# Two weight blocks multiplied with x before it is normalised, and corrected afterwards

## The diff under test

The first two weight blocks are multiplied with x itself as it lands, in the same pass over the groups as the sums for the statistics. The rows' sums of these blocks (a product of the weights with the column of 1/4096, scaled by -4096) come from 64 matmuls of one column, in the middle of chunk 1. VectorE then corrects each of the four products in PSUM: it adds the mean times the weights' sum and multiplies by the inverse deviation. u is made afterwards and serves from block 2 on. The order of loads changes: half blocks of both weights go ahead of x blocks 1 and 3, and the x of chunks 2 and 3 is loaded one step later. The switches SCR_A and SCR_F are 0, so the paths of `kept` and `keep` do nothing; `PA` and `P2A` describe the order of before.

```diff
+        if FOLD and i < 2:
+            pairs = [(i, 0), (i, 1)]
...
+            def head_raw(c):
+
+                p = c % 2
+                for g in range(NG):
+                    n = SQ[(-1, c, g)]
+                    if g % 2 == 0:
+                        t.wait_ge(ux_in[c][g // 2], 16)
+                    for k in (2 * g, 2 * g + 1):
+                        for o in range(2):
+                            j = 2 * o + k // 16
+                            if c == 0 and k % 16 == 0:
+                                t.wait_ge(w_in[j], 16)
+                            m = t.matmul(P[2 * c + o][:],
+                                         W[j][:, k % 16 * 128:(k % 16 + 1) * 128], col(U[c], k),
+                                         start=(k == 0), stop=(k == KT - 1))
+                            if c == 1 and k == 15:
+                                m.then_inc(w_half, 1)
+                            if k == KT - 1:
+                                m.then_inc(mm_unit, 1)
+                    t.wait_ge(bg_a, n + 1)
+                    for j in range(2):
+                        k = 2 * g + j
+                        t.matmul(psM[p][:], onesb[:], col(U[c], k),
+                                 start=(k == 0), stop=(k == KT - 1))
+                        m = t.matmul(psE[p][:], onesb[:], col(sqb[n % NQ], j),
+                                     start=(k == 0), stop=(k == KT - 1))
+                    m.then_inc(hd_pe, 1)
+                    if c == 1 and g == 5:
+                        t.wait_ge(st_a, 1)
+                        for o in range(2):
+                            for k in range(KT):
+                                m = t.matmul(psM[0][:, o:o + 1],
+                                             W[2 * o + k // 16][:, k % 16 * 128:
+                                                                (k % 16 + 1) * 128],
+                                             onesb[:, 0:1], start=(k == 0), stop=(k == KT - 1))
+                        m.then_inc(ws_pe, 1)
...
-            head_stats(0)
-            for i in range(NSTEP):
+            if FOLD:
+                head_raw(0)
+                head_raw(1)
...
+            def unfold(n, c, o):
+
+                v.wait_ge(mm_unit, n + 1)
+                v.wait_ge(ws_a, 1)
+                held(v.scalar_tensor_tensor(P[n][:], mb[c][:], wsn[:, o:o + 1], P[n][:],
+                                            ALU.mult, ALU.add))
+                settle()
+                v.tensor_mul(P[n][:], P[n][:], ib[c][:]).then_inc(fix_ok, 1)
...
                 for g in range(NG):
+                    if FOLD and g == 8 * (1 - c):
+                        unfold(2 * c, c, 0)
+                        unfold(2 * c + 1, c, 1)
                     normalise(c, g)
...
                     square(-1, c, g, grp(U[c], g))
+                    if FOLD and c == 1 and g == 6:
+                        a.wait_ge(ws_pe, 1)
+                        a.activation(wsn[:], psM[0][:, 0:2], AF.Copy,
+                                     scale=-float(D)).then_inc(ws_a, 1)
+                    if FOLD and c == 1 and g == 10:
+                        evacuate(0)
                 inverse(-1, "x", c)
+            if FOLD:
+                evacuate(1)
...
+                if FOLD and b in (0, 2):
+                    weights(0, (b // 2,))
+                    weights(1, (b // 2,))
```

More of the change, by code:

```diff
@@ L25 @@
 SKEW = 8
+SCR_A = 0
+SCR_F = 0
+FOLD = True
+PA = 8
+FIN_A = PA + 1
+FIN_B = 2 * PA + 2
+P2A = [9, 22, 23, 24]
 NW = 5
@@ L34, in build_steps, with stage @@
     steps = []
-    def stage(s, kind, pair, lora_pair):
+    def stage(s, kind, order, pair, lora_pair):
         ls = 0
-        for oc in range(OC):
-            if lora_pair is not None and oc == HPOS:
+        for oc in order:
+            if lora_pair is not None and ls == HPOS:
                 steps.append((s, ls, "H", 0, lora_pair))
@@ L43, in stage @@
             ls += 1
-    stage(0, "A", (0, 1), None)
-    stage(1, "A", (2, 3), (0, 1))
-    stage(2, "F", (0, 1), (2, 3))
+    plain = list(range(OC))
+    stage(0, "A", plain, (0, 1), None)
+    stage(1, "A", plain[OC - SCR_A:] + plain[:OC - SCR_A], (2, 3), (0, 1))
+    stage(2, "F", plain, (0, 1), (2, 3))
     ls = 0
@@ L60, with build_units @@
 NSTEP = len(STEPS)
[L61 to L67, removed]
+def build_units():
+    units = [[] for _ in STEPS]
+    of, place, n = {}, {}, 0
+    for i, (s, ls, kind, oc, chunks) in enumerate(STEPS):
+        if kind == "H":
+            continue
+        pairs = [(c, oc) for c in chunks]
+        if FOLD and i < 2:
+            pairs = [(i, 0), (i, 1)]
+        for c, o in pairs:
+            k = place.get((kind, c), 0)
+            place[(kind, c)] = k + 1
+            units[i].append((n, c, o, k))
+            of[(kind, c, k)] = n
+            n += 1
+    return units, of
+UNITS, UNIT_OF = build_units()
 UNITS_BY = [sum(len(u) for u in UNITS[:i + 1]) for i in range(NSTEP)]
 H_BY = [sum(1 for st in STEPS[:i + 1] if st[2] == "H") for i in range(NSTEP)]
+FIRST = 2 if FOLD else 0
 BG = {0: (2, 3), 1: (0, 1), 2: (2, 3), 3: (0, 1)}
@@ L84, in build_nc @@
     zd = nc.dram_tensor("zd", [2, 4, NG, 128, G2], BF16, kind="Internal").ap()
+    wsA = nc.dram_tensor("wsA", [max(SCR_A, 1), 2, 128, 2048], BF16, kind="Internal").ap()
+    wsF = nc.dram_tensor("wsF", [max(SCR_F, 1), 2, 128, 2176], BF16, kind="Internal").ap()
     with ExitStack() as _es:
@@ L122, in build_nc @@
         el = sb("el", [128, 64], F32)
+        wsn = sb("wsn", [128, 2], F32)
         m1 = sb("m1", [128, 8], F32)
@@ L136, in build_nc @@
         w_half = sem("w_half")
+        w_kept = sems("w_kept", NW)
         h_mm = sem("h_mm")
@@ L152, in build_nc @@
         ln_ok = sem("ln_ok")
+        ws_pe = sem("ws_pe")
+        ws_a = sem("ws_a")
+        fix_ok = sem("fix_ok")
         ib_ok = sem("ib_ok")
@@ L203, in pass1 @@
             a, b = BG[s]
[L204 to L207, removed]
+            if 1 <= ls <= PA:
+                return [(a, g) for g in range(NG * (ls - 1) // PA, NG * ls // PA)]
+            if FIN_A < ls < FIN_B:
+                q = ls - FIN_A
+                return [(b, g) for g in range(NG * (q - 1) // PA, NG * q // PA)]
             return []
@@ L211, in pass2 @@
             a, b = BG[s]
[L212 to L217, removed]
+            if ls in P2A:
+                k = P2A.index(ls)
+                return [(a, g) for g in range(NG * k // len(P2A), NG * (k + 1) // len(P2A))]
+            if FIN_B <= ls < FIN_B + 4:
+                return [(b, 4 * (ls - FIN_B) + g) for g in range(4)]
             return []
@@ L238, in build_nc, with kept @@
                     LEFT.append((4, c, g))
+        def kept(i):
+            s, ls, kind, oc, chunks = STEPS[i]
+            return s == 0 and oc >= OC - SCR_A or kind == "F" and s == 2 and oc >= OC - SCR_F
+        KEPT_BY = {}
+        for i in range(NSTEP):
+            for j in (2 * i, 2 * i + 1):
+                KEPT_BY[j] = (KEPT_BY.get(j - NW, 0)) + kept(i)
         def tensor_program(t):
@@ L290, in half @@
                         t.wait_ge(z_ev, n - 3)
-                if chunk_no == 0 or i == 0:
+                if chunk_no == 0 or i == FIRST:
                     t.wait_ge(w_in[j % NW], 16 * (j // NW + 1))
@@ L294, in half @@
                     k = 16 * kh + q
-                    if i == 0 and k % 2 == 0:
+                    if i == FIRST and k % 2 == 0:
                         t.wait_ge(u_ok, NG * c + k // 2 + 1)
@@ L333, in tensor_program @@
             t.wait_ge(c_v, 3)
-            head_stats(0)
-            for i in range(NSTEP):
-                s, ls, kind, oc, chunks = STEPS[i]
[L337 to L342, removed]
+            if FOLD:
+                head_raw(0)
+                head_raw(1)
+            else:
+                head_stats(0)
+            for i in range(FIRST, NSTEP):
+                s, ls, kind, oc, chunks = STEPS[i]
+                if i == FIRST:
+                    half(i, 0, 0)
+                    half(i, 1, 0)
+                    if not FOLD:
+                        head_stats(1)
+                    half(i, 0, 1)
+                    half(i, 1, 1)
                     continue
@@ L356, in tensor_program @@
                     if kh == 0 and s < 3:
-                        if ls == 9:
+                        if ls == FIN_A:
                             stats(s, "x" if s == 0 else "y", BG[s][0])
-                        if ls == 18:
+                        if ls == FIN_B:
                             stats(s, "x" if s == 0 else "y", BG[s][1])
@@ L391, in accumulate, with unit_sums @@
                     held(v.tensor_add(tgt, tgt, src))
-            def unit_sums(n, c, oc, stage):
+            def unit_sums(n, c, oc, k, stage):
                 p = c % 2
-                z = col(U[c - 2], oc) if stage == 3 else col(zst[p][(oc // 2) % 2], oc % 2)
+                z = col(U[c - 2], oc) if stage == 3 else col(zst[p][(k // 2) % 2], k % 2)
```

(77 more changed lines are left out.)

## The computation

```
x = x + layernorm(layernorm(x) @ W.T + bias)
x = x + layernorm(ffn(layernorm(x)))
ffn(u) = u @ W_base.T + b_base + 2 * sum over the top 2 of 8 experts of w_e * (u @ A_e.T) @ B_e.T
```

## Where the time went without the edit

| | us |
|---|---|
| time, median of 3 runs (2160.01 to 2166.83) | 2166.72 |
| profiled execution | 2162.45 |
| its span, slowest core (all: 2135.5 to 2160.9) | 2160.9 |
| TensorE busy in the span | 1955.0 (90%) |
| VectorE busy | 997.5 (46%) |
| ScalarE busy | 554.5 (26%) |

### One profiled run, no edit

One profiled execution on the slowest core, in us unless ns is written; L12 is line 12 of the kernel. 1 busy time (PEld: TensorE's weight loads), 2 busy tenths in 40 slices (PEclk: granted clock), 3 DMA queues, 4 the chain that ended last, 5 costly groups with the idle time before them and its releaser, 6 DMA issues.

```text
span 2160.9 us, 25525 instructions; the slowest of 8 cores (2135.5 to 2160.9 us)
## 1 busy us (share of the span) xinstructions
PE 1955.0 (90%) x9160; PEld 867.3 (40%) x9160; DVE 997.5 (46%) x1457; ACT 554.5 (26%) x781; POOL 163.4 (8%) x313
## 2 busy tenths in 40 slices
PE   5799999999997987999999898899999999999930
PEld 1144444444443433445443343344544444444410
DVE  2545555521456556631145655652114444511366
ACT  4333332111333334111133333311122111111110
POOL 2011010000000000000000000000000000001100
PEclk8699999999998998999999899899999999999965
DMA  9467765555899897554589899655458999948988
GB/s 157 78 123 133 130 127 89 96 98 93 183 233 245 170 225 191 90 97 79 98 207 236 210 211 229 164 100 102 73 123 203 242 246 241 229 79 141 197 275 285
DMA packets 109278, 352.63 MB, mean 163 GB/s; under 512 B 12384, under 2 KB 12384, under 8 KB 109152
## 3 DMA queue, kind: packets, MB, share of 16 engines
q0 software_dynamic: 44496, 166.38, 48.3%
q1 hardware_dynamic: 64656, 184.61, 26.0%
HBM read 425.03 MB, written 92.27 MB: 239 GB/s over the span
## 4 chain that ended last, share of the span: by engine, by line
PE 62%; DMA 22%; DVE 8%; ACT 3%; issue 3%; SPq 1%; DVEq 0%; POOL 0%; ACTq 0%; POOLq 0%
PE P_ L297 58%; DMA zr_<-zd 15%; DMA xr_<-yd 4%; DVE xr_ L422 3%; ACT sqb_ L600 2%; PE psE_ L297 1%; DMA out<-xr_ 1%; DMA U_<-xT 1%; DVE U_ L442 1%; DVE zr_ L419 1%; DVE U_ L440 1%; DVE zr_ L417 1%; DMA yd<-xr_ 1%; PE P_ L308 1%; SPq L701 1%
## 5 line engine op out<-in xcount | busy, mean ns | idle before, releaser
L297 PE MATMUL P_<-U_,w_ 128*128 128x512 bf16 x8192 | 1839.2, 385 | 67.8 <-ACT sqe_ L588 40.4
L297 PEld LDWEIGHTS P_<-U_,w_ 128*128 128x128 bf16 x8192 | 805.1, 99 | 1085.8 <-issue 151.6
L391 DVE TENSOR_TENSOR accS_<-accS_,zst_ 128x512 f32<-128x512 f32 x186 | 128.5, 691 | 490.4 <-ACT sqe_ L588 489.2
L587 ACT ACTIVATE zst_<-P_,bis 128x512 bf16<-128x512 f32 x192 | 131.2, 683 | 617.4 <-PE P_ L297 442.4
L417 DVE TENSOR_TENSOR zr_<-zr_,mb_ 128x1024 bf16<-128x1024 bf16 x96 | 66.4, 691 | 265.6 <-DMA zr_<-zd 265.1
L588 ACT ACTIVATE sqe_<-P_,bis 128x512 bf16<-128x512 f32 x256 | 174.3, 681 | 0.0
L404 DVE TENSOR_TENSOR accQ_<-accQ_,sqe_ 128x512 f32<-128x512 f32 x248 | 169.8, 685 | 0.0
L624 ACT CAST U_<-xr_ 128x1024 bf16<-128x1024 f32 x64 | 66.9, 1045 | 355.8 <-DVE xr_ L422 355.8
L665 POOL DMA_DIRECT2D w_<-wF x144 | 76.0, 528 | 921.0 <-PE P_ L297 447.2
L587 ACT ACTIVATE U_<-P_,bis 128x512 bf16<-128x512 f32 x64 | 44.0, 687 | 375.1 <-PE P_ L308 328.8
L662 POOL DMA_DIRECT2D w_<-wA x128 | 68.0, 533 | 935.6 <-PE P_ L297 915.5
(11 more groups left out here) (66 smaller groups left out, 418.2 us busy)
## 6 DMA issues: line engine op xcount, KB each, us to landing
w_<-wF POOLq DMA_DIRECT2D x144, 544.0 KB, 8.4
w_<-wA POOLq DMA_DIRECT2D x128, 512.0 KB, 5.6
xr_<-xT SPq DMA_DIRECT2D x64, 512.0 KB, 10.2
yd<-xr_ SPq DMA_DIRECT2D x64, 512.0 KB, 7.7
xr_<-yd SPq DMA_DIRECT2D x64, 512.0 KB, 8.4
out<-xr_ SPq DMA_DIRECT2D x64, 512.0 KB, 6.3
zd<-zst_ SPq DMA_DIRECT2D x96, 256.0 KB, 5.4
zr_<-zd SPq DMA_DIRECT2D x96, 256.0 KB, 11.2
```

What stands on the lines that cost most here:

```text
L297: m = t.matmul(bank[:], wt[:, q * 128:(q + 1) * 128], col(U[c], k), start=(k == 0), stop=(k == KT - 1 and kind != "F"))
L391: held(v.tensor_add(tgt, tgt, src))
L587: a.activation(z, P[n % 4][:], AF.Identity, bias=b)
```

## Measured

Run time went down by 0.85%.

| | before | after |
|---|---|---|
| time, median, us | 2166.72 (2160.01 to 2166.83, 3 runs) | 2146.22 (2144.28 to 2147.95, 4 runs) |
| ratio to before, 95% interval | | 0.9915 (0.9889 to 0.9941) |
| profiled execution, us | 2162.45 | 2147.95 |
| its span, slowest core, us | 2160.9 | 2146.4 |
| spans of all cores, us | 2135.5 to 2160.9 | 2117.1 to 2146.4 |

The ratio is 18.4 us of 2166.72, with an interval of 13 to 24 us. The interval is wide beside the gain, so its place is read from the traces of the start. One run of the kernel before (2390.57 us) and one of a later experiment (2295.33 us) fell in a slower state of the chip and are left out of all medians here.

The account below looks back on a forecast made before the run. The prediction took a serial chain to bound the first 109 us, the only part acted on. Hiding two blocks saves 28 us, u of chunk 1 comes 11 later, so 17 are saved: 2149 us, eight times in ten between 2139 and 2160.

Parts of the forecast that it names:

- the start is a serial chain: First 109 us: x lands at the DMA limit, then statistics, VectorE's u at 1.4 us a group, and trickling matmuls.
- TensorE is dense behind it: From 108.33 us TensorE runs without a gap, 0.22 us a matmul, 14.1 us per weight block on both chunks.
- Two hidden blocks: While x lands, two more blocks are multiplied, three done instead of one: 28 us of TensorE's dense time go.
- u of chunk 1 later by 11: At the start, u of chunk 1 is complete near 119 us against 108 before, taking 11 from the 28 saved.
- The pass over chunk 0: At the start, chunk 0's last block lands near 43 us and TensorE ends that chunk near 48.
- The inverse: After chunk 0's pass, its chain of some 5 us holds the squares of chunk 1, and so TensorE.
- The column sums: Within chunk 1's part of the start, they take TensorE about 6 us.
- The pass over chunk 1: 28 us of matmuls, about 6 for column sums and 2 at the low clock: chunk 1 ends near 89 us.
- u of chunk 1 was complete: After chunk 1: inverse 5 us, two corrected units 3, u 22, so u is complete near 119 us.
- The other side: Gaps at weight waits and inverse keep the clock at 0.50: 55 us more, near 2200 us; slower by over 0.3%: 0.06.

## Looking back

### Why the prediction was right, and where its reasons were not

The kernel became faster because the statistics of the second chunk no longer wait behind the first chunk's normalisation. Moving those sums alone, with no product on raw x, took the kernel to 0.9932 of its time, 2148.99 us, and brought the start of the next stage's sums forward by 16.1 us, of the 19.6 that the whole change brings. With both products on raw x kept and that wait put back, the kernel took 2165.06 us, ratio 1.0008, and that start came 2.9 us later than before. So to be rid of the wait is worth 16 us without the products and 22 with them, and the two products are worth 3.5 us without the wait and -2.9 with it (put back, it is a little harder than before, as TensorE has nothing to do in it). In the trace before, the wait is one number: ScalarE stood 21.24 us between its second and third square of chunk 1, released by TensorE's sums, while x of that chunk landed.

- **That the start is a serial chain, and that TensorE is dense behind it: held.** TensorE was dense from 108.33 us before and from 116.49 after, and 19.6 us of the gain are already there when stage 1 sums its first outputs. The Trainium skill (Perfetto Trace Analysis, Optimization Strategy) advises finding the gaps on the limiting engine and making what releases them start sooner; the 21.24 us and the moved sums are such a case, though the gap stood on ScalarE, not on TensorE.
- **Two hidden blocks, 28 us, less u of chunk 1 later by 11, leaves 17: the sum held, as a cause it did not.** Measured it is 28 less 8 (u complete at 116.3 instead of 108.2), 20 us. But the later u is the mixture of two changes: the order alone makes it complete at 92.2, 16 us earlier, and the multiplying with raw x then delays it by 24. So that work on two blocks nets about 4 us, 28 less 24, and the prediction credited it with everything. The order of TensorE's program was in the text of the kernel before, but the sum never asked what it was worth by itself. That the total came out so near is partly luck, as the next terms show.
- **The terms, with errors that offset each other.** The pass over chunk 0 ended near 51 us, forecast 48, as TensorE's longer groups and not only the transfers held it. The inverse held TensorE for 4.20 us, forecast 5. The column sums took 1.74 us, forecast 6, a term for which no row stood: 64 matmuls of one column at 27 ns each. The Trainium skill (TensorE: Matmul & The Clock Gate, Back-to-back issue gap) puts the floor for so few columns at about 25 ns, from which 1.6 us for 64 is an estimate, and the trace agrees. The pass over chunk 1 ended at 86.4 us, forecast 89, by that term less the late pass over chunk 0, and u of chunk 1 was complete at 116.3, forecast 119.
- **The other side, a clock that stays low through the passes and costs 55 us: did not come.** The granted clock was 0.91 from 20 to 60 us and 1.00 from 60 to 80. After TensorE's idle 4.20 us the next eight matmuls took 3.2 us where eight at full clock take 1.73, so that gap cost about 1.5 us more; a wait of 2.37 us for x at 32 us cost as much.

Why the products on raw x net so little is shown by taking one block instead of two (2135.94 us, ratio 0.9868), and where the time goes is read from the traces (us from the start):

| | inverse of chunk 0 starts | inverse of chunk 1 starts | u of chunk 1 complete | blocks done by then |
|---|---|---|---|---|
| before | 34.1 | 81.6 | 108.2 | 1 |
| sums moved alone | 34.7 | 65.6 | 92.2 | 1 |
| one block on raw x | 42.1 | 71.5 | 99.6 | 2 |
| two blocks, the change | 51.2 | 86.7 | 116.3 | 3 |
| two blocks, the wait put back | 51.5 | 110.7 | 140.3 | 3 |

One block on raw x makes u of chunk 1 complete 7.4 us later than the moved sums alone, for 14 us of dense work saved. That begins with chunk 0: its inverse starts 7.4 us later, since two half blocks of weights land ahead of its x. At 3.1 us a transfer (with the sums moved alone, seven landed from 40.34 to 62.31 us) they account for an estimated 6.3 us. Behind that, the pass over chunk 1 is 1.5 us shorter and VectorE's correction ahead of u adds about as much. The second block makes u 16.7 us later for another 14: 9.1 us by the inverse of chunk 0 (two more half blocks of weights, and TensorE's longer groups), 6.2 by the longer pass over chunk 1, and 1.5 by one more product that VectorE corrects ahead of u.

A group takes TensorE six matmuls with one block, 1.30 us, and eight with two, 1.73 us; its x takes 1.57 us to land. In both kernels most squares of chunk 1 wait for TensorE's sums (0.24 and 0.67 us before nearly each), and x is there; with the sums moved alone they mostly wait for x (1.45 us before the last ones). So the longer group lies on the chain in either, and that a group shorter than its transfer would cost nothing is not shown. What remains in every variant is VectorE's 16 groups of u, 22.4 us, in which TensorE does one chunk's part of one block, mostly at the lower clock level (a granted clock of 0.50 from 100 to 120 us after the change). To shorten it, or to load the weights behind chunk 0's x, was not tried.

### What to carry to other kernels

When a change hides work and also reorders an engine's program, price the order by itself before crediting the hidden work: here one moved line brings four fifths of the gain. A wait that another engine shows (21 us on an engine that is 26% busy) can be the kernel's start, if what it holds is the next link of the chain. Work put under a transfer has prices of its own: its operands land ahead of the data, its engine's time a tile grows, and what it leaves to be corrected comes later. Here the first block paid half of its 14 us, and the second cost about 3 us more than the 14 it saved.

### What the runs showed of the hardware

Matmuls of one column ran at 27 ns each (64 in 1.74 us) with a new 128x128 weight tile for each, so summing a weight tile costs an eighth of a matmul of 512 columns (216 ns by the pass over a group, 8 in 1.73 us). The Trainium skill's formula for the gap of single matmuls (TensorE: Matmul & The Clock Gate, Back-to-back issue gap) gives, as an estimate, 215.8 ns for 512 columns at full clock, and the trace agrees.
